# New engine orders for an attention and mixture-of-experts layer: three bank pairs for the first maxima, and earlier expert loads

### Which function is being tuned?

```python
q, k, v = proj(x, Wq), proj(x, Wk), proj(x, Wv)      # 16 heads of 8
q = q * cos + rotate_half(q) * sin
k = k * cos + rotate_half(k) * sin
attn = softmax(einsum('bhsd,bhtd->bhst', q, k) / HEAD_DIM ** -0.5)
x = layernorm(x + (attn @ v) @ Wo.T)
...
scores = sigmoid(xf @ gate_w.T)
_, sel = top_k(scores + expert_bias, 2)
h = square(relu((x_token * score) @ w_up[expert].T))       # bf16
routed = h @ w_down[expert].T                              # bf16
shared = square(relu(xf @ shared_w_up.T)) @ shared_w_down.T
x = layernorm(x + sum_of_two(routed) + shared)
```

### What does the change do?

Only the five order strings change. The first-chunk scores rotate over bank pairs (4,5), (0,1), (2,3) instead of (2,3), (4,5), with (6,7) used once. The filler matmul `fl.1` goes; `qr.0` moves behind `pq.1`; the centring of Wo (`wc.0`) moves from the middle of the first-chunk scores to behind `ex.2`; the V projection (`vp.0`) moves ahead of `ex.0`. Of the placements of key and query parts, `kk.0` and `kk.1` move from ScalarE's queue to SyncE's, `kq.5` and `qq.4` the other way, and `qq.0` moves from ScalarE's queue to SyncE's behind the first -max transfer `nd.0`. The expert transfers `le.0` to `le.4` move from between `lo.4` and `om.1` to between `lo.2` and `hi.4`. Later steps trade places and engines (`cv.0` from ScalarE to VectorE, for example).

```diff
 PE_ORDER = """
-an.0@0,1 fl.1@7 kp.0@2 pq.0@3 kp.1@0 qr.0@1 pq.1@0 mf.0@2,3 mf.1@4,5 wc.0@1 mf.2@2,3 mf.3@4,5 mf.4@2,3 nt.0@1
-mf.5@4,5 mf.6@2,3 mf.7@4,5 nt.1@1 ex.0@6,7 mx.8@2,3 ex.1@0,1 mx.9@4,5 vp.0@6 nt.2@7 mx.10@0,1 ex.2@2,3 ex.3@4,5
-mx.11@6,7 mx.12@0,1 ex.4@2,3 ex.5@4,5 mx.13@6,7 ex.6@2,3 nt.3@0 ex.7@4,5 mx.14@0,1 mx.15@6,7 pv.0@2 mx.16@4,5
+an.0@0,1 kp.0@2 pq.0@3 kp.1@0 pq.1@1 qr.0@3 mf.0@4,5 mf.1@0,1 mf.2@2,3 mf.3@4,5 mf.4@0,1 mf.5@2,3 nt.0@4
+mf.6@6,7 mf.7@0,1 nt.1@4 vp.0@5 ex.0@6,7 mx.8@2,3 ex.1@4,5 mx.9@0,1 ex.2@6,7 nt.2@2 mx.10@4,5 ex.3@2,3
+mx.11@0,1 wc.0@6 ex.4@4,5 ex.5@2,3 mx.12@6,7 mx.13@0,1 ex.6@4,5 mx.14@6,7 nt.3@2 pv.0@3 mx.15@4,5 ex.7@0,1 pv.1
...
-ga.2@6 ct.2@7 u0.1@1 ex.30@2,3 ex.31@4,5 pv.12@7 pv.13 pv.14 pv.15 u2.1@6 u0.2@4 y0.0@5 y1.0@7 ys.0@6 u1.1@2
-cc.3@3 ct.3@4 u1.2@5 u2.2@2 ga.3@7 u1.3@6 u0.3@4 ys.1@2 u2.3@3 y0.1@1 su.0@2 ys.2@0 y1.1@3 y0.2@5 y1.2@1 su.1@4
-y0.3@0 ys.3@3 y1.3@1 su.2@5 su.3@3
+cc.2@5 ct.1@2 u1.1@3 u0.0@4 ct.2@5 ga.2@6 ex.30@2,3 ex.31@0,1 pv.12@4 pv.13 pv.14 pv.15 u0.1@5 y0.0@6 y1.0@7
+u2.2@5 u0.2@4 u1.2@0 cc.3@1 ct.3@4 y0.1@0 ys.0@6 u2.3@1 ga.3@5 u1.3@6 y1.1@4 u0.3@7 su.0@1 ys.1@0 ys.2@5 y0.2@7
+y1.2@6 su.1@0 y0.3@5 y1.3@6 ys.3@4 su.2@7 su.3@4
 ACT_ORDER = """
-ka.0 ka.1 qa.0 mq.0 mq.1 mq.3 c0.0 kk.0 kk.1 c0.1 c1.0 mq.4 mq.5 c1.1 wt.0 mq.6 qq.0 c0.2 nr.0 c1.2 nr.1 pr.0
+qa.0 ka.1 ka.0 mq.0 mq.1 c0.0 mq.2 c0.1 mq.4 mq.5 c1.1 mq.6 mq.7 c1.0 kq.5 nr.0 c1.2 qq.4 c0.2 nr.1 vt.0 pr.0
...
 SP_ORDER = """
-kq.2 kk.3 kq.5 qq.4 kk.4 qq.3 qq.1 nd.0 rr.4 rr.2 rr.5 nd.1 nd.2 rr.3 rr.1 rr.0 nd.3 nd.4 nd.5 nd.6 nd.7 nd.8
-nd.9 st.0 st.1 st.2 st.3
+kq.2 kk.0 qq.3 kk.1 kk.4 kk.3 qq.1 nd.0 qq.0 rr.2 rr.3 rr.4 nd.1 rr.1 rr.5 rr.0 nd.2 nd.3 nd.4 nd.5 nd.6 nd.7
+nd.8 nd.9 st.0 st.1 st.2 st.3
...
 POOL_ORDER = """
-rq.0 rq.1 n1.0 n1.1 mq.7 c2.0 ar.0 hi.0 lo.0 c2.1 n1.2 c2.2 hi.1 lo.1 hi.2 ng.0 lo.2 hi.3 lo.3 hi.4 lo.4 le.0
-hi.5 le.1 lo.5 om.0 le.2 le.3 hi.6 le.4 om.1 hi.7 lo.7 hi.8 pw.0 om.2 lo.9 gd.0 cb.1 bi.0 sf.0 pw.1 gd.1 pw.2
+rq.0 rq.1 n1.1 n1.0 ng.0 c2.0 hi.0 lo.0 c2.1 ar.0 n1.2 c2.2 hi.1 lo.1 hi.2 lo.2 le.0 le.1 hi.3 lo.3 le.2 le.3
+le.4 hi.4 lo.4 hi.5 lo.5 om.0 hi.6 lo.6 om.1 hi.8 lo.8 hi.9 lo.9 om.2 pw.0 h1.0 e1.0 gd.0 s2.0 pw.1 pw.2 gd.1
...
```

More of the change, by code:

```diff
@@ L54 @@
 PE_ORDER = """
-an.0@0,1 fl.1@7 kp.0@2 pq.0@3 kp.1@0 qr.0@1 pq.1@0 mf.0@2,3 mf.1@4,5 wc.0@1 mf.2@2,3 mf.3@4,5 mf.4@2,3 nt.0@1
-mf.5@4,5 mf.6@2,3 mf.7@4,5 nt.1@1 ex.0@6,7 mx.8@2,3 ex.1@0,1 mx.9@4,5 vp.0@6 nt.2@7 mx.10@0,1 ex.2@2,3 ex.3@4,5
-mx.11@6,7 mx.12@0,1 ex.4@2,3 ex.5@4,5 mx.13@6,7 ex.6@2,3 nt.3@0 ex.7@4,5 mx.14@0,1 mx.15@6,7 pv.0@2 mx.16@4,5
-ex.8@0,1 pv.1 mx.17@6,7 ex.9@0,1 mx.18@4,5 nt.4@3 pv.2 ex.10@0,1 mx.19@6,7 pv.3 ex.11@0,1 ex.12@4,5 mx.20@6,7
-pv.4@3 mx.21@0,1 nt.5@2 mx.22@6,7 ex.13@4,5 pv.5 ex.14@0,1 mx.23@4,5 ex.15@6,7 pv.6 mx.24@4,5 mx.25@0,1
@@ L60 @@
-ex.16@6,7 nt.6@2 pv.7 ex.17@4,5 mx.26@6,7 cc.0@2 ex.18@0,1 mx.27@4,5 ct.0@2 ex.19@6,7 pv.8@3 ex.20@0,1
-ex.21@6,7 mx.28@4,5 pv.9 nt.7@2 ex.22@0,1 ex.23@4,5 mx.29@6,7 pv.10 u0.0@2 ex.24@0,1 mx.30@4,5 ex.25@6,7 nt.8@2
-pv.11 mx.31@0,1 ex.26@4,5 ga.0@2 u2.0@3 u1.0@6 cc.1@7 ex.27@0,1 ex.28@4,5 ex.29@2,3 nt.9@7 cc.2@6 ct.1@7 ga.1@0
-ga.2@6 ct.2@7 u0.1@1 ex.30@2,3 ex.31@4,5 pv.12@7 pv.13 pv.14 pv.15 u2.1@6 u0.2@4 y0.0@5 y1.0@7 ys.0@6 u1.1@2
-cc.3@3 ct.3@4 u1.2@5 u2.2@2 ga.3@7 u1.3@6 u0.3@4 ys.1@2 u2.3@3 y0.1@1 su.0@2 ys.2@0 y1.1@3 y0.2@5 y1.2@1 su.1@4
@@ L65 @@
-y0.3@0 ys.3@3 y1.3@1 su.2@5 su.3@3
+an.0@0,1 kp.0@2 pq.0@3 kp.1@0 pq.1@1 qr.0@3 mf.0@4,5 mf.1@0,1 mf.2@2,3 mf.3@4,5 mf.4@0,1 mf.5@2,3 nt.0@4
+mf.6@6,7 mf.7@0,1 nt.1@4 vp.0@5 ex.0@6,7 mx.8@2,3 ex.1@4,5 mx.9@0,1 ex.2@6,7 nt.2@2 mx.10@4,5 ex.3@2,3
+mx.11@0,1 wc.0@6 ex.4@4,5 ex.5@2,3 mx.12@6,7 mx.13@0,1 ex.6@4,5 mx.14@6,7 nt.3@2 pv.0@3 mx.15@4,5 ex.7@0,1 pv.1
+mx.16@6,7 ex.8@0,1 mx.17@4,5 pv.2 nt.4@2 mx.18@0,1 ex.9@6,7 pv.3 ex.10@4,5 mx.19@6,7 ex.11@0,1 ex.12@2,3
+mx.20@4,5 mx.21@6,7 pv.4@0 mx.22@2,3 ex.13@4,5 pv.5 nt.5@1 ex.14@6,7 mx.23@4,5 ex.15@2,3 pv.6 mx.24@6,7
@@ new lines @@
+ex.16@4,5 mx.25@2,3 pv.7 nt.6@1 ex.17@4,5 mx.26@6,7 cc.0@1 ex.18@2,3 mx.27@4,5 ex.19@6,7 pv.8@1 ex.20@2,3
+mx.28@4,5 ex.21@6,7 nt.7@0 pv.9 ex.22@2,3 mx.29@4,5 ex.23@6,7 pv.10 ex.24@2,3 mx.30@4,5 ex.25@6,7 nt.8@0 pv.11
+ex.26@2,3 mx.31@4,5 ct.0@0 cc.1@1 u2.0@6 u1.0@7 ex.27@4,5 ex.28@2,3 ex.29@0,1 nt.9@7 ga.0@6 ga.1@7 u2.1@4
+cc.2@5 ct.1@2 u1.1@3 u0.0@4 ct.2@5 ga.2@6 ex.30@2,3 ex.31@0,1 pv.12@4 pv.13 pv.14 pv.15 u0.1@5 y0.0@6 y1.0@7
+u2.2@5 u0.2@4 u1.2@0 cc.3@1 ct.3@4 y0.1@0 ys.0@6 u2.3@1 ga.3@5 u1.3@6 y1.1@4 u0.3@7 su.0@1 ys.1@0 ys.2@5 y0.2@7
@@ L66 @@
+y1.2@6 su.1@0 y0.3@5 y1.3@6 ys.3@4 su.2@7 su.3@4
 """
 ACT_ORDER = """
-ka.0 ka.1 qa.0 mq.0 mq.1 mq.3 c0.0 kk.0 kk.1 c0.1 c1.0 mq.4 mq.5 c1.1 wt.0 mq.6 qq.0 c0.2 nr.0 c1.2 nr.1 pr.0
-pr.1 nr.2 vt.0 pr.2 pr.3 pr.4 pr.5 nr.3 pr.6 pr.7 pr.8 pr.9 nr.4 pr.10 pr.11 pr.12 nr.5 pr.13 pr.14 pr.15 pr.16
-nr.6 pr.17 cv.0 pr.18 pr.19 cd.0 pr.20 pr.21 pr.22 pr.23 r0.0 pr.24 nr.8 pr.25 pr.26 sr.0 gx.0 r1.0 cv.1 pr.27
-pr.28 pr.29 cd.2 gx.1 pr.30 sr.2 pr.31 cb.2 gx.2 h0.0 sq.0 r2.1 s0.0 r1.1 cv.3 cb.3 r2.2 h1.1 r0.3 gx.3 r1.3
@@ L72 @@
-r2.3 sq.3 h2.3 h1.2 h1.3 s0.2 s0.3
+qa.0 ka.1 ka.0 mq.0 mq.1 c0.0 mq.2 c0.1 mq.4 mq.5 c1.1 mq.6 mq.7 c1.0 kq.5 nr.0 c1.2 qq.4 c0.2 nr.1 vt.0 pr.0
+pr.1 nr.2 pr.2 pr.3 wt.0 pr.4 pr.5 pr.6 nr.3 pr.7 pr.8 nr.4 pr.9 pr.10 pr.11 pr.12 pr.13 nr.5 pr.14 pr.15 pr.16
+nr.6 pr.17 pr.18 pr.19 pr.20 pr.21 pr.22 pr.23 pr.24 pr.25 pr.26 cv.1 cd.0 r1.0 pr.27 pr.28 pr.29 gx.0 h2.0
+cd.1 cd.2 r0.0 cb.2 sr.1 pr.30 gx.1 h2.1 pr.31 sq.1 gx.2 sq.0 r0.1 r0.2 cv.3 cd.3 r2.2 r2.3 sr.3 h1.2 h2.3 gx.3
+r0.3 r1.3 h0.3 h1.3 s0.2 s1.3
@@ L73 @@
 """
 SP_ORDER = """
-kq.2 kk.3 kq.5 qq.4 kk.4 qq.3 qq.1 nd.0 rr.4 rr.2 rr.5 nd.1 nd.2 rr.3 rr.1 rr.0 nd.3 nd.4 nd.5 nd.6 nd.7 nd.8
-nd.9 st.0 st.1 st.2 st.3
+kq.2 kk.0 qq.3 kk.1 kk.4 kk.3 qq.1 nd.0 qq.0 rr.2 rr.3 rr.4 nd.1 rr.1 rr.5 rr.0 nd.2 nd.3 nd.4 nd.5 nd.6 nd.7
+nd.8 nd.9 st.0 st.1 st.2 st.3
 """
 DVE_ORDER = """
-tk.0 tq.0 tk.1 rk.0 mq.2 tq.1 tr.0 rf.0 rf.1 rf.2 rf.3 rf.4 rf.5 rf.6 rf.7 rm.8 rm.9 rm.10 rm.11 rm.12 rm.13
-rm.14 rm.15 rm.16 rm.17 rm.18 rm.19 t1.0 rc.0 rm.20 rm.21 rm.22 rm.23 t2.0 lo.6 rm.24 rm.25 rm.26 t1.1 rc.1
@@ L81 @@
[L81 to L84, removed]
+tk.0 tq.0 tk.1 rk.0 tq.1 mq.3 tr.0 rf.0 rf.1 rf.2 rf.3 rf.4 rf.5 rf.6 rf.7 rm.8 rm.9 rm.10 rm.11 rm.12 rm.13
+rm.14 rm.15 rm.16 rm.17 rm.18 t1.0 rm.19 rm.20 rm.21 rm.22 rc.0 rm.23 t2.0 rm.24 rm.25 rm.26 cv.0 rm.27 t1.1
@@ L85 @@
+hi.7 rc.1 lo.7 rm.28 nr.7 t2.1 cb.0 rm.29 rm.30 nr.8 t1.2 rm.31 r2.0 rc.2 va.0 cb.1 nr.9 t2.2 sr.0 r2.1 cv.2
+r1.1 va.1 si.0 bi.0 h1.1 tp.0 ix.0 pk.0 h0.0 sr.2 va.2 si.1 si.2 t1.3 pa.0 rc.3 tp.1 bi.2 om.3 t2.3 ix.1 pk.1
+tp.2 r1.2 s0.0 cb.3 va.3 sq.2 ba.0 s1.0 s0.1 ix.2 s1.1 pk.2 b2.0 si.3 s2.3 pa.2 a2.0 ba.1 tp.3 sf.3 ix.3 ba.2
+pk.3 s1.2 s0.3 b2.1 a2.1 ba.3 b2.2 a2.2 no.0 b2.3 a2.3 no.1 no.2 no.3
 """
 POOL_ORDER = """
-rq.0 rq.1 n1.0 n1.1 mq.7 c2.0 ar.0 hi.0 lo.0 c2.1 n1.2 c2.2 hi.1 lo.1 hi.2 ng.0 lo.2 hi.3 lo.3 hi.4 lo.4 le.0
@@ L88 @@
-hi.5 le.1 lo.5 om.0 le.2 le.3 hi.6 le.4 om.1 hi.7 lo.7 hi.8 pw.0 om.2 lo.9 gd.0 cb.1 bi.0 sf.0 pw.1 gd.1 pw.2
-pa.0 ff.0 sq.1 bi.1 sq.2 e1.0 e1.1 e1.2 s2.1 sf.1 s2.2 om.3 h2.1 pa.1 ff.1 h0.2 pw.3 gd.3 h2.2 pa.2 sf.2 bi.3
-ff.2 h0.3 s2.3 sf.3 ff.3 e1.3 v2.0 p2.0 v2.1 p2.1 v2.2 p2.2 v2.3 p2.3
+rq.0 rq.1 n1.1 n1.0 ng.0 c2.0 hi.0 lo.0 c2.1 ar.0 n1.2 c2.2 hi.1 lo.1 hi.2 lo.2 le.0 le.1 hi.3 lo.3 le.2 le.3
+le.4 hi.4 lo.4 hi.5 lo.5 om.0 hi.6 lo.6 om.1 hi.8 lo.8 hi.9 lo.9 om.2 pw.0 h1.0 e1.0 gd.0 s2.0 pw.1 pw.2 gd.1
@@ L91 @@
+s2.1 sf.0 gd.2 bi.1 s2.2 sf.1 e1.1 sf.2 ff.0 h0.1 h0.2 e1.2 pa.1 pw.3 ff.1 h2.2 gd.3 bi.3 v2.0 ff.2 sq.3 pa.3
+ff.3 p2.0 v2.1 p2.1 e1.3 v2.2 p2.2 v2.3 p2.3
 """
```

### What does the profiler show before the change?

How to read it: one execution, slowest core, us unless ns; L and a number is a source line. 1 busy time by engine, 2 the same in 40 slices (tenths; PEclk the granted TensorE clock), 3 DMA queues, 4 the chain that set the end, 5 groups by cost and what they waited for, 6 DMA issues and landing times.

```text
span 81.7 us, 2885 instructions; the slowest of 8 cores (80.8 to 81.7 us)
## 1 busy us (share of the span) xinstructions
PE 69.6 (85%) x1098; PEld 49.5 (61%) x1098; DVE 66.4 (81%) x130; ACT 54.1 (66%) x100; POOL 33.2 (41%) x87
## 2 busy tenths in 40 slices
PE   0199999899796699979899999899999899999800
PEld 0056554322473357756667777589989799999700
DVE  4884599899999999988989988599783478688870
ACT  0750437340779975776768999799989396997300
POOL 7910249980200104147030020313459567495850
PEclk9999999999999999999999999999999999999996
DMA  1719304772201200455913000000000000000013
GB/s 41 241 41 172 99 0 128 212 206 72 59 8 34 64 2 8 38 92 78 135 17 36 2 8 4 2 9 0 1 8 0 8 0 0 8 0 0 0 41 87
DMA packets 4820, 4.01 MB, mean 49 GB/s; under 512 B 1192, under 2 KB 4296, under 8 KB 4808
## 3 DMA queue, kind: packets, MB, share of 16 engines
q1 hardware_dynamic: 3192, 2.44, 11.2%
q0 software_dynamic: 848, 0.75, 7.0%
q10 hardware_dynamic: 768, 0.64, 2.8%
HBM read 2.72 MB, written 0.26 MB: 37 GB/s over the span
## 4 chain that ended last, share of the span: by engine, by line
PE 54%; DVE 12%; issue 9%; POOL 7%; DMA 7%; ACT 5%; POOLq 1%; ACTq 0%
PE ps L477 16%; PE ps L458 8%; PE ps L419 7%; DVE negmax L791 6%; PE ps L431 5%; ACT probs L654 4%; PE ps L391 4%; DMA tab_sb<-in_tab 4%; DMA kq_op<-negrow 3%; DVE negmax L796 3%; POOL hid L1111 3%; PE ps L515 2%; PE ps L371 2%; PE ps L526 1%; PE ps L486 1%
## 5 line engine op out<-in xcount | busy, mean ns | idle before, releaser
L654 ACT ACTIVATE probs<-ps 128x1024 f32<-128x1024 f32 x32 | 31.2, 1017 | 4.3 <-PE ps L458 4.1
L796 DVE TENSOR_REDUCE negmax<-ps 128x2 f32<-128x1024 f32 x24 | 28.0, 1212 | 1.8 <-PE ps L431 1.6
L477 PE MATMUL ps<-probs,v_op 128*32 128x128 f32 x512 | 17.0, 275 | 0.4 <-issue 0.3
L477 PEld LDWEIGHTS ps<-probs,v_op 128*32 128x32 f32 x512 | 13.4, 109 | 2.3 <-issue 1.4
L458 PE MATMUL ps<-kq_op 64*128 64x128 bf16 x256 | 12.1, 217 | 1.7 <-ACT probs L654 0.9
L458 PEld LDWEIGHTS ps<-kq_op 64*128 64x128 bf16 x256 | 7.9, 94 | 6.0 <-ACT probs L654 2.2
L1042 POOL CAST negpart<-negmax 128x8 bf16<-128x8 f32 (+1 forms) x9 | 1.7, 189 | 22.5 <-DVE negmax L796 18.7
L791 DVE TENSOR_REDUCE negmax<-ps 128x2 f32<-128x1024 f32 x8 | 9.6, 1222 | 0.6 <-PE ps L419 0.4
L431 PE MATMUL ps<-kq_op 64*128 64x512 bf16 x48 | 9.1, 380 | 0.9 <-DVE negmax L796 0.5
L419 PE MATMUL ps<-roped,masked_q 64*128 64x512 f32 x32 | 8.7, 630 | 0.7 <-DVE negmax L791 0.5
L689 ACT ACTIVATE relu_bf<-ps 128x512 bf16<-128x512 f32 x8 | 4.7, 598 | 2.4 <-PE ps L526 2.3
(11 more groups left out here) (130 smaller groups left out, 135.8 us busy)
## 6 DMA issues: line engine op xcount, KB each, us to landing
kq_op<-parts SPq DMA_DIRECT2D x9, 64.0 KB, 2.1
post_sb<-in_post SPq DMA_DIRECT2D x1, 524.0 KB, 4.6
kq_op<-parts SPq DMA_DIRECT2D x2, 192.0 KB, 3.0
xt<-in_x_t SPq DMA_DIRECT2D x1, 256.0 KB, 3.2
kq_op<-parts ACTq DMA_DIRECT2D x2, 128.0 KB, 2.3
kq_op<-parts SPq DMA_DIRECT2D x2, 128.0 KB, 2.7
upm<-in_up_main POOLq DMA_DIRECT2D x1, 256.0 KB, 4.0
dnm<-in_down_main POOLq DMA_DIRECT2D x1, 256.0 KB, 4.1
```

The source lines that it names most:

```text
L477: m = mm(dst[rows:rows + VCOLS, P * a:P * (a + 1)], v_op[:, t, 2 * pair_of(a, i) + w, :], probs[:, q % RING, j, P * t:P * (t + 1)], start= ...
L654: nc.scalar.activation(probs[:, q % RING, 2 * (n % 2):2 * (n % 2) + 2, :], two_banks("ex", n), ACT.Exp, scale=SCALE).then_inc(probs_ready, 1)
L796: nc.vector.tensor_reduce(negmax[:, n, :], two_banks("mx", n), AX.X, ALU.max, negate=True)\
```

### How fast was the old version?

| what | us |
|---|---|
| median of 3 runs | 83.96 (83.28 to 84.33) |
| profiled execution, its own time | 83.49 |
| its span, first to last instruction, slowest core | 81.7 |
| TensorE matmul busy | 69.6 (85%) |
| VectorE busy | 66.4 (81%) |
| ScalarE busy | 54.1 (66%) |
| GpSimd busy | 33.2 (41%) |

### What was expected?

The prediction summed idle time of whichever engine limits each stretch, VectorE in the head and TensorE later. Gains of 0.6 us in the head and 0.2 in the middle made 0.8 off 83.96, giving 83.15 us, range 82.0 to 84.3.

### Faster or slower?

The edit cost 3.0% of the run time.

The changed kernel took 86.23 us (median of 4 runs, 85.87 to 86.47) against 83.62 us for the kernel before (4 runs, 83.28 to 84.33): ratio 1.0298, 95% interval 1.0178 to 1.0419. The ratio is taken only over the executions in which neither die ran longer at a lower granted clock than the other, so it isn't the quotient of the two medians. The kernel is slower, clear of the noise, though the interval leaves just open whether by more than 2%, and it lies outside the forecast of 82.0 to 84.3 us. The profiled execution took 85.87 us, its slowest core a span of 84.0 us against 81.7.

A forecast was written before the change was run, and what follows sets the result against it.

The forecast's parts named there:

- The gain of 0.2 us from moving the expert loads: Middle: one -max transfer took 2.38 us during expert loads; issuing them earlier and apart leaves it alone, 0.2 us gained.
- The way to the other side: Slower case: expert loads delay two -max transfers by 1 us each, head gains nothing, 85.7 us; slower by over 2%: 0.04.
- The head's gain of 0.6 us: Head, where VectorE limits: the first-chunk maxima end about 0.6 us earlier.
- the filler matmul that went: Head, ahead of the key projection: without its 0.43 us and with the rest projection later, first scores begin about 0.4 us earlier.
- the third pair of banks: Head, first-chunk maxima: TensorE can run ahead, saving only one gap, about 0.2 us.
- the one visible gap: Head, between two and six of the first-chunk maxima: 0.22 us, in which TensorE ran the centring of Wo.
- a late placement of query parts: Head: part of the gain is lost if a placement behind the first -max transfer on SyncE lands last; no size given.
- a gain ahead arrives at the end: Later stretches: whatever is gained ahead arrives at the end, unless the new order opens holes.
- nothing was to be had later: Later, TensorE limits, idle 0.94 us in 21 to 26, nothing in 46 to 51 and 71 to 76; order can't shorten these.
- the new order of the last chunk: Last chunk: its changed order was counted as nothing.

### Why was the prediction wrong?

The prediction was 83.15 us, 0.8 us less than the 83.96 of the kernel before (exactly, that makes 83.16); measured were 86.23 us, 2.6 us more than the kernel before beside it. **The main cause is the early issue of the expert weights.** With them alone put back, and all the rest of the change kept, the kernel took 82.69 us (0.9813 of the kernel before beside it); with them alone moved early in the kernel before it took 88.05 us (1.051). Either way round the move costs 4.1 to 4.3 us. It works through one small transfer. Before the exponent scores can run, a transfer must carry the negated row maxima of their group into the score operand. The third of these (4 KB) was issued at 23.02 us, right behind 0.38 MB of up weights issued from GpSimd's queue at 21.99 and 22.78, and landed 4.72 us later, where it takes 1.65 us without them. TensorE idled 3.21 us for it, from 24.66 to 27.87 us, and its clock was granted at 0.50 from 26 to beyond 31 us. The issue of the weights didn't hold the maxima up on GpSimd, which prepares them: the transfer went out 2.05 us behind the first of the later maxima, and 2.06 us with the weights put back.

Point by point:

- **The gain of 0.2 us from moving the expert loads: the step that failed.** I read that one transfer of maxima took 2.38 us beside the loads in the kernel before, and counted taking the loads away from it as a gain, with nothing for what they would meet instead, though the prediction itself said that they may meet another. The runs showed a loss of 4.1 to 4.3 us in its place. I hadn't looked at how much work TensorE holds between the issue of each such transfer and its first use. At the third it is 1.64 us, just what a transfer of 1.65 us needs, so all that the weights add becomes a wait. With the same two up transfers issued one group later, the fourth transfer of maxima had 2.20 us of work behind its issue and took 3.41 us, TensorE waited only 1.35 us, the clock stayed at 1.00, and the kernel took 83.37 us. The place made the loss in two ways, a transfer longer by 1.31 us and 0.56 us less work to hide it.
- **The way to the other side was named and under-rated.** The prediction's way to a slower kernel was that the loads delay two transfers of maxima by 1 us each and the head gains nothing, for 85.7 us, at 4 chances in 100 for slower by over 2%. That it comes near 86.23 us is partly luck: one transfer was late, by 3.07 us (4.72 - 1.65), the head did gain, and the clock, which it leaves out, made up for that.
- **The clock was in no term.** The prediction has no word on what a wait does to it. With fourteen filler matmuls in the wait, behind which the scores began no earlier, the clock stayed at 1.00 and the kernel took 84.89 us: the half clock cost 1.3 us of the loss (1.2 to 1.6 by the run that it is compared with), and the wait alone 2.2 us (84.89 - 82.69). The Trainium skill, page "TensorE: Matmul & The Clock Gate", section "HAM oscillation — how this bites in real kernels", tells that a wait on a transfer can send the engine back to half clock, so that the work behind it pays too; the trace agrees, with 32 matmuls of P x V in 1.84 us behind the wait and in 1.08 us once the clock was back.
- **The head's gain of 0.6 us: right way, too small.** The first of the later row maxima began at 21.67 us before and 20.57 us after (median of eight cores), 1.1 us earlier. The prediction gave 0.4 us to the filler matmul that went and 0.2 us to the third pair of banks. The first of the eight reductions began 0.25 us earlier (medians of 11.75 and 11.5 us, of cores that spread by 0.9 to 1.8 us). The term that I had mis-sized was the third pair of banks: I allowed it only the one visible gap, "since a reduction costs 1.24 us whatever the banks". With two pairs the eight took 10.00 us on every core, six in a row 7.43; with three they took 9.14 us, 1.14 each, though the mean of one is 1.22 us in both. That is 0.86 us. The likely reason is the handoff to TensorE and back, which follows each reduction where two pairs alternate, while reductions whose scores lie ready overlap a little; no run changed the banks alone, so it isn't shown. The gap itself I had also misread: the centring of Wo ended at 13.40 us and the gap began at 14.29; what VectorE waited for there was the next masked scores. The loss that the prediction allowed for a late placement of query parts didn't come: the first exponent scores ran at 20.06 us without a wait.
- **That a gain ahead arrives at the end, and that nothing was to be had later**, held in part. TensorE is busy 5.00 of 5.00 us at 46 to 51 and 71 to 76 in both kernels. But with the expert transfers put back a lead of 1.48 us on the slowest core shrank to 0.36 us at the end of the last P x V, with waits of 2.2 us in all for transfers of maxima on the way, against 0.5 before. And the new order of the last chunk, counted at nothing, was worth 0.5 us: from the last P x V to the end 16.2 us, against 16.7. The changed kernel lagged 2.80 us at the end of the last P x V (67.76 against 64.96) and 2.3 us at the end.
- **The rival cause**, more rest placements ahead in SyncE's own queue, is out: with the three extra ones moved behind it the transfer still took 4.69 us and the kernel 86.53 us. What the placements do cost is small: the second transfer of maxima had its row ready at 19.35 us and went out at 20.39, behind three of them, and TensorE waited 0.56 us for it, also in the kernel of 82.69 us. The Trainium skill, page "DMA: Bandwidth & Descriptors", section "Issuing engines are not separate DMA queues", says that transfers of all issuing engines run on the same 16 engines and interleave. The trace agrees: the weights go out from GpSimd's queue and the maxima from SyncE's, the engines were busy 0.56 of the time from 21 to 26 us and 0.87 from 26 to 31, and the small transfer landed late.

What stays open: how long a small transfer takes at a given distance behind a load, and what the second of the two up transfers costs by itself. With only the first left early (and the down weights moved as well) the third transfer of maxima took 4.04 us and the wait was 2.53 us, but a second wait of 1.98 us came in at the fifth, and the total stayed at 86.3 us.

### What carries over to other kernels?

Before moving a bulk load, list the small transfers that it can meet and, for each, the work that its waiting engine still has when it is issued; put the load where that work is longest, and not right ahead of a transfer that has none to spare. In five cases here the wait was the transfer's time less that work, and 0.14 us. Price a stall of TensorE with what runs behind it at half clock as well: here 1.3 us on top of the 2.2 that the wait cost. Try one more buffer for a reduction than the alternation seems to need: here eight reductions took 0.86 us less, and the visible gap was 0.22.

### What did the hardware show that I had not expected?

- A transfer of 4 KB took 1.65 us with no weights beside it early in the kernel and 1.9 to 2.2 us later, with the transfer engines 2 to 5% busy; why the later ones take longer isn't shown. Behind 0.26 to 0.38 MB of weights from another queue it took 2.4 to 5.6 us. All these are from the slowest cores of the eight kernels.
- VectorE's reductions of 128x1024 elements take 1.22 us each by their own records, and yet eight in a row end after 9.14 us, 1.14 each, where three pairs of banks serve them.
- On the slowest core of the changed kernel the clock was granted at 1.00 up to 26 us and at 0.50 behind it, read in windows of 1 us; TensorE had then been idle for 1.3 us. Where the half clock began only behind the wait, on a busy TensorE, the kernel lost the most (88.05 us).
- The first key projection (two records) took 1.91 or 1.92 us on every core and the second, the same work, 1.02 to 1.91 us from core to core, in the kernels before and after alike, while the granted clock reads 1.00 over the whole head. The start of everything behind it moves by as much, so single cores of two kernels aren't to be compared to better than some tenths of a microsecond there.
